# Three gather sweeps of a graph kernel: landed gathers are counted by fours of tiles where they were counted by eights

## The diff under test

The gathers are the same and go to the same places in the ring. POOL waits for four of them in place of eight, each time after the next four have been issued, and raises `landed` 98 times a sweep in place of 49. The four semaphores `s.g` are used in turn by fours. The wait of POOL for a free place in the ring (`s.done`) stays with every eight tiles. The table's word 16 holds the four of the batch's last edge tile plus one.

```diff
+HC = GC // 2
...
                         pool.wait_ge(s.done, ws[m] & 127)
                         pool.sem_inc(order, 1)
-                    for i in range(GC):
-                        gather(ring[:, (m * GC + i) * D:(m * GC + i + 1) * D], t_y[k], srct_i[:, c * GC + i:c * GC + i + 1], NP - 1, s.g[m])
-                    if c == 3 and k == 0:
-                        pool.wait_ge(tables, 1)
-                    if c:
-                        pool.wait_ge(s.g[(c - 1) % 4], 16 * GC * ((c - 1) // 4 + 1))
-                        pool.sem_inc(s.landed, 1)
-                pool.wait_ge(s.g[(NC - 1) % 4], 16 * GC * ((NC - 1) // 4 + 1))
+                    for n in (2 * c, 2 * c + 1):
+                        for i in range(n * HC, (n + 1) * HC):
+                            at_slot = i % (4 * GC) * D
+                            gather(ring[:, at_slot:at_slot + D], t_y[k], srct_i[:, i:i + 1], NP - 1, s.g[n % 4])
+                        if n == 7 and k == 0:
+                            pool.wait_ge(tables, 1)
+                        if n:
+                            pool.wait_ge(s.g[(n - 1) % 4], 16 * HC * ((n - 1) // 4 + 1))
+                            pool.sem_inc(s.landed, 1)
+                pool.wait_ge(s.g[(2 * NC - 1) % 4], 16 * HC * ((2 * NC - 1) // 4 + 1))
                 pool.sem_inc(s.landed, 1)
...
-            link(v.tensor_scalar(st_r[:, :, 16], by7(et_i)[:, :, B - 1], 3, None, ALU.logical_shift_right))
+            link(v.tensor_scalar(st_r[:, :, 16], by7(et_i)[:, :, B - 1], 2, None, ALU.logical_shift_right))
```

## The computation

```python
h = jnp.maximum(_layernorm(x), 0.0)
deg = segment_sum(edge_weight, dst)
dinv = where(deg > 0, rsqrt(deg), 0.0)
w = dinv[src] * edge_weight * dinv[dst]
y, out = h, h * 0.25
for _ in range(3):                      # the three sweeps
    y = segment_sum(y[src] * w[:, None], dst)
    out = out + y * 0.25
x = x + out
h = jnp.maximum(_layernorm(x), 0.0)
x = x + attention_and_gated_update(h, ...)
```

## Baseline

| what | value |
|---|---|
| median of 3 runs | 3600.04 us (3599.3 to 3609.0) |
| the profiled execution, its time and its span | 3593.77 us, 3592.0 us |
| PE, DVE, POOL busy | 66%, 61%, 65% of the span |
| first and last gather of the sweeps start at | 345.0 us, 1899.6 us |
| POOL idle before the first gather of sweeps 2 and 3, released by the store of `t_y` | 17.55 us, 18.42 us |
| POOL idle before the first gather after sweep 3 | 43.52 us, released by the store of `t_xr` |
| granted TensorE clock during the sweeps | 0.50 |

### Profiler output for the unedited kernel

The page is one execution under the profiler, slowest core; times in us unless marked ns, Lnnn a source line. Parts: engine busy times, 40 slices in busy tenths (PEclk is TensorE's granted clock), DMA queues, the critical chain, the costliest instruction groups (busy, mean ns, idle before and its releaser), DMA issues.

```text
span 3592.0 us, 55082 instructions
## 1 busy us (share of the span) xinstructions
PE 2366.5 (66%) x11346; PEld 2090.8 (58%) x11347; DVE 2176.6 (61%) x7064; ACT 1143.4 (32%) x3773; POOL 2336.6 (65%) x2372
## 2 busy tenths in 40 slices
PE   3131777786787776777784667886666666666664
PEld 1020677775777775666673556786555555555553
DVE  7896755554555544998784222112776667767676
ACT  0292111111111111111114663112555454554553
POOL 0001777776777776777773777776677776777775
PEclk7555555555555555555555555555788777877877
DMA  7004811111111122775447999785000100000100
GB/s 152 0 1 147 86 52 52 52 52 42 53 49 56 50 58 59 206 214 152 137 142 219 263 262 231 200 214 121 20 23 23 24 23 22 23 23 23 24 23 14
DMA packets 457315, 322.22 MB, mean 90 GB/s; under 512 B 320145, under 2 KB 354446, under 8 KB 457138
## 3 DMA queue, kind: packets, MB, share of 16 engines
q1 hardware_dynamic: 243122, 176.17, 18.1%
q0 software_dynamic: 75328, 76.20, 9.9%
q10 hardware_dynamic: 138688, 68.17, 6.6%
HBM read 191.73 MB, written 136.45 MB: 91 GB/s over the span
## 4 chain that ended last, share of the span: by engine, by line
POOL 21%; PE 18%; issue 16%; DMA 15%; DVE 8%; ACT 7%; SPq 2%; ACTq 1%; POOLq 0%; DVEq 0%
POOL space L511 21%; DMA space<-t_y,srct_i 7%; DMA space<-t_h 6%; PE psum L973 6%; PE psum L926 3%; PE psum L878 3%; ACT space L734 2%; PE psum L942 2%; DVE scr L1529 2%; ACT space L722 2%; DVE scr L1520 1%; PE psum L954 1%; PE psum L955 1%; ACTq L734 1%; ACT scr L751 1%
## 5 line engine op out<-in xcount | busy, mean ns | idle before, releaser
L511 POOL DMA_INDIRECT space<-t_y,srct_i x1176 | 1162.0, 988 | 633.1 <-issue 321.6
L878 PE MATMUL psum<-space 128*128 x4704 | 1089.9, 425 | 0.1
L878 PEld LDWEIGHTS psum<-space 128*128 128x128 f32 x4704 | 1028.7, 330 | 15.4 <-issue 0.2
L1367 DVE TENSOR_SCALAR space<-iota_n,drel,space 128x128 f32<-128x128 f32 x2352 | 642.7, 360 | 521.5 <-PE psum L880 512.6
L659 ACT ACTIVATE space<-psum,space 128x64 f32<-128x64 f32 x1176 | 256.6, 329 | 1363.9 <-PE psum L880 1363.9
L515 POOL DMA_INDIRECT out_dram<-scr,lst x392 | 398.0, 1015 | 197.0 <-issue 127.9
L511 POOL DMA_INDIRECT big<-t_xr,lst x392 | 386.0, 985 | 175.4 <-issue 131.2
L511 POOL DMA_INDIRECT space<-t_dst,lst x392 | 383.5, 978 | 119.5 <-issue 119.5
L926 PE MATMUL psum<-space 128*128 x1568 | 363.4, 425 | 0.0
L926 PEld LDWEIGHTS psum<-space 128*128 128x128 f32 x1568 | 342.8, 330 | 4.9
L876 PE MATMUL psum<-zeros_b 128*128 128x64 bf16 x336 | 78.1, 232 | 389.1 <-POOLq L566 212.5
(11 more groups left out here) (373 smaller groups left out, 2898.2 us busy)
## 6 DMA issues: line engine op xcount, KB each, us to landing
t_y<-space ACTq DMA_DIRECT2D x147, 256.0 KB, 2.3
space<-t_h SPq DMA_DIRECT2D x113, 256.0 KB, 3.0
work<-t_y SPq DMA_DIRECT2D x98, 256.0 KB
space<-t_rel SPq DMA_DIRECT2D x112, 224.0 KB, 4.0
space<-t_y,srct_i POOLq DMA_INDIRECT x1176, 2.4
t_dst<-space ACTq DMA_DIRECT2D x57, 256.0 KB, 4.0
t_dst<-work ACTq DMA_DIRECT2D x56, 256.0 KB, 4.3
t_y<-space SPq DMA_DIRECT2D x49, 256.0 KB, 2.1
```

The source lines that it names most:

```text
L511: pool.indirect_dma_start(out=dst_ap, out_offset=None, in_=table, in_offset=bass.IndirectOffsetOnAxis(ap=idx, axis=0)).then_inc(s, 16)
L878: T.matmul(acc[:, bass.ds(off[B + i], D)], hotf[m][:, i * P:(i + 1) * P], ring_w[:, bass.ds(off[i], D)], start=False, stop=False)
L1367: v.tensor_scalar(hotf[m][:, i * P:(i + 1) * P], iota_n[:, :], drel[:, c:c + 1], wst[:, c:c + 1], ALU.is_equal, ALU.mult).then_inc(s.hot, 1)
```

## Timing with the edit

The edit hardly moved the run time (-0.25%).

Over 17 runs of each, the median went from 3602.15 us to 3592.52 us. The ratio is 0.9975 with a 95% interval of 0.9964 to 0.9986: by the ratio 9.0 us less, between 5 and 13.

A forecast was written before the change was run, and what follows sets the result against it. The prediction took POOL's gathers to set the pace inside sweeps, leaving only the sweep ends to gain. Savings of 3.3, 3.5 and 4.1 us there, 10.9 us, taken from 3600.0 gave 3589.1 us; predicted 3589 us, between 3581 and 3598.

The forecast's parts named there:

- the 0.3% to which the forecast gave a chance of 0.44: Whole kernel: the changed kernel's time lies within 0.3% of the time before; chance 0.44.
- the larger chance, 0.48: Whole kernel: the changed kernel is faster by over 0.3%; chance 0.48.
- POOL sets the pace inside a sweep, so earlier signals gain nothing there.: Inside sweep 2: 392 gathers at 1.26 us fill 495.2 us; TensorE, busy 381 us, has slack, so shorter waits give nothing.
- Batch 109 moves ahead of the last landing and batch 110 does not.: Sweep ends: batch 109 ends near tile 385, so moves ahead; 110, near 388, probably stays, otherwise another 2 to 7 us go.
- The saving is 3.3 + 3.5 + 4.1 = 10.9 us, and all three ends hand it on.: Sweep ends: one batch saved at each, 10.9 us in all, passed on since POOL's next gathers wait for the stores.
- The 49 more waits of a sweep cost POOL nothing.: Inside sweeps: a gather behind a wait begins after the same 0.30 us as any other, so added waits cost 0.
- The way to the other side: POOL runs dry under slow landings.: Sweep 3: POOL runs dry 1 us at 20 of 98 waits, adding 20 us, about 3609 us; slower had chance 0.08.

## Looking back

### Why the prediction was right, and where one step of it missed

The main cause of the measured 9.0 us (ratio 0.9975 [0.9964, 0.9986]) is the end of each sweep: of the three batches of TensorE that waited there for the last landing (109 to 111) one no longer does, and the three pauses of POOL there shrink by 3.30, 3.92 and 4.08 us. With the last eight tiles alone counted by fours the kernel was as fast (0.9976 [0.9966, 0.9986]); with everything but the last eight by fours it was not faster (1.0005 [0.9996, 1.0014]). The gain came out as 0.25%, inside the 0.3% to which the forecast gave a chance of 0.44; the larger chance, 0.48, stood on more than 0.3%. The interval, 0.14% to 0.36%, leaves room for both.

- *POOL sets the pace inside a sweep, so earlier signals gain nothing there.* Right. Sweep 2 took 495.80 us after and 495.20 before, and the run with fours everywhere except at the ends shows no gain.
- *Batch 109 moves ahead of the last landing and batch 110 does not.* Right: two batches follow the last signal in each sweep, and three did before.
- *The saving is 3.3 + 3.5 + 4.1 = 10.9 us, and all three ends hand it on.* Right in size: 11.3 us in one execution, 11.5 in another (pauses of 14.24, 14.50 and 39.30 us). The measured 9.0 us, 5 to 13, agrees with that; what was lost inside the sweeps is too little to be told from the spread.
- *The 49 more waits of a sweep cost POOL nothing.* This step missed. POOL had not a single gap above 0.33 us inside the sweeps before; it has seven now, 6.6 us over the usual take-up, at nearly the same tiles in two executions. The row the step rested on, 0.30 us behind a wait, was one of a wait for eight, and says nothing of one that leaves fewer gathers in the queue. What the gaps cost in the end is little and not shown closely: the run with fours everywhere but at the ends took 1.8 us more by its ratio, with an interval from -1.4 to 5. The sweeps of the changed kernel were 2.2 and 4.2 us longer than before in two executions, but 3.3 of the 4.2 arose in sweep 2, which has no gap; over five executions without a gap there, that sweep took between 493.9 and 498.5 us.
- *The way to the other side: POOL runs dry under slow landings.* The mechanism is real and was too weak for fours. It was put at 20 us, in sweep 3 alone, and came to 3.6 us there, and 4.5 of the 6.6 us of all the gaps stand where POOL's sequencer also loads numbers for the ring's waits, so late landings are only a part of it. The forecast laid them to the norm's loads in sweep 3, and that does not quite fit: three of the four gaps of sweep 3, with 3.5 of the 3.6 us, fall while the norm stores 3432 KB to `t_xr` (1748.85 to 1762.07 and 1819.46 to 1833.07 us), though the loads go on through the whole sweep. No run took that store away. Counted by twos POOL running dry rules: 92 gaps of 75.5 us in all, 61.6 of them behind waits, against 23.0 us saved at the ends, and the kernel is 48 us slower (1.0134 [1.0116, 1.0152]).

Why a wait that stands behind gathers can be free is shown by the timeline of the kernel before, at the start of sweep 2, which began with a gather at 866.42 us:

```profile
876.40 0.94 POOL L511 DMA_INDIRECT space<-t_y,srct_i  x1 [0.30 <-issue]
877.65 0.94 POOL L511 DMA_INDIRECT space<-t_y,srct_i  x1 [0.30 <-DMA space<-t_y,srct_i]
...
877.76 0.23 PE L876 MATMUL psum<-zeros_b 128*128 128x64 bf16 x1 [13.27 <-POOLq L566]
```

In the program the first raise of `landed` stands behind 16 gathers. It reaches TensorE at 877.76 us, when POOL has only just begun its tenth. So the sequencer had put all 16 into a queue and waited ahead of the engine, with six still to come. With fours the same raise stands behind eight gathers and reached TensorE at 868.84 us, when the sixth had just begun (868.75) and two were to come, some 3.7 us of work. As the next gather starts about 0.8 us after its wait is passed, a landing some 3 us later than this one would stop POOL, by this estimate.

A gather's row is 0.94 us long, but it lands a median of 2.4 us after its issue. By the Trainium skill, Perfetto Trace Analysis, section "DMA Instruction — SWDGE (GPSIMD)", the profile's end of such an instruction is the end of writing descriptors, not of moving data. The trace agrees that the end of the row is not the landing; what the engine does until then no run here shows.

The profiled execution of the changed kernel spans 3596.7 us against 3592.0, and is not evidence against the gain: the part behind the sweeps, which the change does not touch, lay between 1648.0 and 1663.0 us in six profiled executions.

### What to carry to other kernels

When an engine sets the pace, look for the gain of finer signals at the ends of its stages, where it waits for the consumer to drain: count the consumer's batches behind the last landing, and split only the last signal. Here the last eight tiles by fours gave as much as the whole change (0.9976 against 0.9975), with no gap inside. A wait on POOL's queue is free as long as enough gathers are queued to cover a slow landing and whatever else the sequencer does before it issues the next one; how many that takes is read from the gaps, not from the median landing.

### What the runs showed of the hardware that was not expected

Landings are far from their median where other transfers are under way. In the changed kernel the last gather of sweep 3 starts at 1893.46 us and TensorE gets its tile at 1901.98 us, 8.5 us later; at the end of sweep 1 the same takes 3.8 us (847.31 to 851.09). In sweep 3 a store of 3432 KB to `t_xr`, issued 3.4 us before that gather, is still landing: it takes 13.7 us. The loads of `t_y` for the norm run there too, so which of them holds the landing up is not shown.

```profile
1890.08 0.43 SPq L454 DMA_DIRECT2D t_xr<-big  x1
...
1893.46 0.94 POOL L512 DMA_INDIRECT space<-t_y,srct_i  x1 [0.30 <-issue]
```

A few microseconds of gaps cannot be read from the length of one execution. With fours everywhere but at the ends nine gaps summed to 6.2 us, and the sweeps were 0.3 us shorter than those of before. Its gathers of sweep 1 were busy for 381.4 us against 384.7; but in the run with only the last eight tiles by fours, which waits as before up to there and has no gap at all, they were busy for 381.2 us. So the gathers' own time differs by more than 3 us between executions, and what the gaps cost is hidden in that.
